# Swin blocks of a four-layer kernel: one pair of banks for scores and transposes, own banks for the MLP, a new order of all parts, and the maxima subtracted by POOL

## The chip, the cores and the metric

The kernel runs on one core of one Trainium2 chip. A core has TensorE (PE, with its weight loads shown as PEld), VectorE (DVE), ScalarE (ACT), GpSimd (POOL) and SyncE (SP, which here only issues transfers). The metric is the device time of one execution in microseconds. Before the change the median of three runs is 6295.87 us (6292.12 to 6301.31).

## The reference

The input is 8 images of 64 channels and 64x64 pixels, float32. Four layers follow one another: an attention over all 4096 pixels (softmax over the keys) with residual, a second one with the softmax over the queries, two Swin blocks, and an adaptive 9x9 blur with instance normalisation. The change touches only the Swin layer:

```
t = layernorm(x)                                   # over 64 channels, once, before both blocks
for shift in (0, 4):                               # the two blocks
    h = layernorm(t); roll by -shift; cut into 8x8 windows (64 tokens each)
    q, k, v = h @ qkv_w + qkv_b                    # 8 heads of 8 channels
    p = softmax(q k^T * 8**-0.5 + relative bias (+ mask if shifted))
    t = t + (p v) @ proj_w + proj_b                # windows back, roll back
    t = t + gelu(layernorm(t) @ fc1_w + fc1_b) @ fc2_w + fc2_b
```

## The kernel before

`_swin` runs once for each block: `w0` (not shifted, with the extra layernorm "pe" in front, so `LA` is 2) and `w1` (shifted, `LA` is 1). A block works through 32 chunks (8 images, 4 chunks each). A chunk is 16 windows, two channel halves of 64 partitions side by side, 512 columns; it has 4 quads of 4 windows, so there are 128 quads in a block. Both blocks have one program per engine, and each is a loop over `steps()`: for iteration `it` and step `u` (0 to 3), quad `n = it * 4 + u`. Nothing plans the order at run time; each engine does its parts in the order written, and semaphores hold it.

Four chunks and three quads are in work at once. In step `n` TensorE makes `scores(n+1)`, `transposes(n)` and `products(n-1)`; around them stand the parts of chunk `a = it+1` (layernorms, q and k, v) and of chunk `c = it-1` (`turn_o`, `projection`, layernorm, `hidden`), and `second_layer` of chunk `f = it-2`.

Softmax of a quad: `scores` (PE, L1230) into PSUM tile `s_ps`; `add_bias` (DVE, L1102) reads it and writes `p`; `maxima` (DVE, L1107) takes the negated maximum for each row and head into `nmx`; `subtract` (DVE, L1112) adds `nmx` to `p`; `exponentials` (ACT, L1021); `transposes` (PE, L1239) into PSUM tile `pt_ps`; `transposed` (ACT, L1027) copies them to `pt`; `products` (PE, L1254); `outputs` (DVE, L1122 and L1124) divides by the sums. `p`, `nmx` and `kb` have two buffers; `pt` has one. `keys` (POOL, L980) makes `kb`, the keys masked for each head, two quads ahead.

A layernorm has 3 PE parts (`mean` L1199, `square_sums` L1205, `spread` L1215) with DVE `centre` (L1087), ACT `squares` (L1001), ACT `variance` (L1005), POOL `power` (L969), DVE `normal` (L1091) and ACT `scaled` (L1016) between them; it uses column block 0 of `lin_a` for chunk `a` and `lin_c` for chunk `c`. `query_key` (L1273), `values` (L1282), `turn_o` (L1291), `projection` (L1299), `hidden` (L1313) and `second_layer` (L1318) are the linear layers; `key_query` (L1140, L1143), DVE `values` (L1151), `turned` (L1032), `residual` (L1136), `gelu` (L1038) and `finished` (L1132) take their results out of PSUM.

All 8 PSUM banks are used: `lin_a` 2, `lin_c` 1, `s_ps` 2, `pt_ps` 2, `o_ps` 1. The MLP has none of its own: `hidden` writes `lin_c` and `lin_a[:, 1]`, `second_layer` writes `lin_c`, and `turn_o` waits until `finished` has read it.

## Time and profile before

| what | value |
|---|---|
| median of three runs | 6295.87 us |
| the profiled execution, its own time | 6290.16 us |
| its span | 6288.4 us |
| PE busy | 5703.6 us (91%), mean granted clock 0.942 |
| DVE, ACT, POOL busy | 4560.6 us (73%), 3941.7 us (63%), 2135.9 us (34%) |
| scores of `w0`: first start | 3736.6 us |
| scores of `w1`: last start | 5832.2 us |

The Swin layer is thus about a third of the span. Mean durations there, from the view that groups instructions by line over 4000 to 4600 us, in us: DVE `add_bias` 1.225, `maxima` 1.213, `outputs` 0.250 + 0.291, `normal` and `centre` 0.688, `finished` 0.750, `residual` 0.742, `key_query` 0.743 + 0.740, `values` 4 of 0.420; ACT `exponentials` 1.051, `transposed` 1.024, `squares` 0.630, `scaled` 0.814, `turned` 0.597, `gelu` 0.687 + 0.681, a table load 1.283 (one before the first `gelu` and one before the next `exponentials`), `variance` 0.168. 

How to read a timeline row: start and duration in us, engine, line, operation, tile written <- tiles read, shapes, how many instructions were merged; in brackets how long the engine had been idle before, and what ended the wait. A float32 matmul leaves more than one record. "PEclk" is the TensorE clock that was granted, 1.00 being the 2.4 GHz level and 0.50 the 1.2 GHz level.

### The profile page before, as it was taken

Reading aid. Unit: us, or ns where it says so; the run is one execution under the profiler, and the core shown is the slowest. Engines: PE = TensorE matmul, PEld = TensorE weight load, DVE = VectorE, ACT = ScalarE, POOL = GpSimd, SP = SyncE. Lnnn points to the kernel's source line nnn. Section 1 sums busy time; section 2 is a strip of 40 time slices with the busy share of each in tenths; the row PEclk is TensorE's granted clock in tenths of the full one; section 3 lists DMA queues with packets and bytes.
Section 4 is the critical chain, followed back from the end, with each engine's and each line's share of the span. In section 5 each row is a group of like instructions: output and inputs, shape, how many; then the busy total and the mean of one; then the engine's idle time right before and its main releaser. Section 6 shows DMA issues by size and latency. Waiting matters only on the chain. (4 is left out here: it accounts for less than half of the span.)

```text
span 6288.4 us, 106006 instructions
## 1 busy us (share of the span) xinstructions
PE 5703.6 (91%) x42656; PEld 2512.2 (40%) x42656; DVE 4560.6 (73%) x7037; ACT 3941.7 (63%) x4349; POOL 2135.9 (34%) x2004
## 2 busy tenths in 40 slices
PE   7999999999999969999999979999997888888566
PEld 2222222222222212222222236666664566666355
DVE  6666666666666549999999957777775777777477
ACT  4777777777777747777777744455453455555465
POOL 2566566656666621112112112222221222222000
PEclk9999999999999979999999989898987999999688
DMA  1110101101010021111111000000001011111243
GB/s 33 23 26 16 31 9 33 24 16 33 8 26 16 9 46 34 24 38 38 38 38 31 14 19 17 15 18 17 16 18 26 14 18 20 20 19 15 73 119 92
DMA packets 214410, 179.00 MB, mean 28 GB/s; under 512 B 175713, under 2 KB 178529, under 8 KB 204705
## 3 DMA queue, kind: packets, MB, share of 16 engines
q1 hardware_dynamic: 213920, 172.23, 12.4%
q8 instruction: 338, 5.54, 0.4%
q14 instruction: 152, 1.24, 0.1%
HBM read 112.78 MB, written 47.71 MB: 26 GB/s over the span
## 5 line engine op out<-in xcount | busy, mean ns | idle before, releaser
L214 POOL TENSOR_TENSOR a_sum_p<-a_sum_p,a_p 128x512 f32<-128x512 f32 x960 | 1233.3, 1285 | 731.4 <-ACT a_p L265 729.4
L265 ACT ACTIVATE a_p<-a_s_ps 128x1024 f32<-128x1024 f32 x1024 | 1044.1, 1020 | 434.5 <-PE a_s_ps L460 427.6
L714 DVE TENSOR_SCALAR_CACHE_REDUCE a_p<-a_s_ps 128x1024 f32<-128x1024 f32 x1024 | 1212.8, 1222 | 69.6 <-PE a_s_ps L778 39.6
L680 ACT ACTIVATE a_p<-a_p,a_nrow 128x4096 f32<-128x4096 f32 x256 | 949.8, 3711 | 412.7 <-DVE a_nrow L717 412.7
L473 PE MATMUL a_acc<-a_p,a_vt 128*64 128x512 f32 x4096 | 1104.2, 617 | 0.6 <-ACT a_accs L251 0.6
L790 PE MATMUL a_acc<-a_p,a_vs 128*64 128x512 f32 x4096 | 1001.0, 610 | 1.1 <-ACT a_res L687 0.5
L345 DVE TENSOR_SCALAR_CACHE_REDUCE a_srow<-a_s_ps 128x1024 f32<-128x1024 f32 x512 | 626.4, 1223 | 345.7 <-PE a_s_ps L448 345.7
L355 DVE TENSOR_REDUCE a_mparts<-a_s_ps 128x1 f32<-128x1024 f32 x512 | 626.2, 1223 | 239.0 <-PE a_s_ps L448 239.0
L969 POOL TENSOR_TENSOR w_rstd<-w_var,w_minus_half 128x8 f32<-128x8 f32 x160 | 275.8, 1724 | 1386.8 <-ACT w_var L1005 1386.8
L448 PE MATMUL a_s_ps<-a_ks,a_qs 96*128 96x512 f16 x2048 | 627.2, 388 | 17.6 <-DMA a_ks<-a_hb 12.9
L460 PE MATMUL a_s_ps<-a_qs,a_ks 97*128 97x512 f16 x2048 | 620.7, 385 | 2.6 <-DMA a_qs<-a_mrow 2.1
L1027 ACT ACTIVATE w_pt<-w_pt_ps 128x1024 f32<-128x1024 f32 x256 | 262.2, 1024 | 537.9 <-PE w_pt_ps L1239 530.9
L273 ACT ACTIVATE a_srow<-a_srow,a_zb 128x1024 f32<-128x1024 f32 x512 | 583.2, 1139 | 13.8 <-DVE a_zb L353 13.8
L642 POOL TENSOR_TENSOR a_rz<-a_z,a_minus_one 128x1 f32<-128x1 f32 x256 | 141.1, 551 | 1125.1 <-ACT a_p L680 1125.1
L1102 DVE TENSOR_TENSOR w_p<-w_s_ps,w_bias 128x1024 f32<-128x1024 f32 x256 | 313.4, 1224 | 170.2 <-PE w_s_ps L1230 167.8
L460 PEld LDWEIGHTS a_s_ps<-a_qs,a_ks 97*128 97x128 f16 x2048 | 119.0, 98 | 791.9 <-issue 698.5
L790 PEld LDWEIGHTS a_acc<-a_p,a_vs 128*64 128x64 f32 x4096 | 251.2, 137 | 416.4 <-issue 414.1
L778 PE MATMUL a_s_ps<-a_qs,a_ks 32*128 32x512 f16 x2048 | 372.4, 390 | 42.4 <-DMA a_ks<-a_packed 20.3
L473 PEld LDWEIGHTS a_acc<-a_p,a_vt 128*64 128x64 f32 x4096 | 202.6, 134 | 435.8 <-issue 423.0
L980 POOL TENSOR_TENSOR w_kb<-w_k,w_hmask 128x512 f32<-128x512 f32 x256 | 265.1, 1046 | 243.3 <-PE w_s_ps L1230 191.9
L1239 PE MATMUL w_pt_ps<-w_ident,w_p 128*128 128x128 f32 x2048 | 324.8, 310 | 6.8 <-ACT w_p L1021 6.8
L778 PEld LDWEIGHTS a_s_ps<-a_qs,a_ks 32*128 32x128 f16 x2048 | 95.4, 91 | 579.6 <-DVE a_p L714 500.1
(170 smaller groups left out, 7732.3 us busy)
## 6 DMA issues: line engine op xcount, KB each, us to landing
bl_s<-bl_drow SPq DMA_DIRECT2D x8, 2048.0 KB, 7.4
a_xa<-x SPq DMA_DIRECT2D x8, 1024.0 KB, 7.6
a_xr<-x SPq DMA_DIRECT2D x16, 512.0 KB, 6.7
a_rden<-a_rrow SPq DMA_DIRECT2D x64, 128.0 KB, 2.9
after_attention<-a_res SPq DMA_DIRECT2D x64, 128.0 KB, 2.4
a_xa<-after_attention SPq DMA_DIRECT2D x8, 1024.0 KB, 7.6
a_xr<-after_attention SPq DMA_DIRECT2D x16, 512.0 KB, 8.5
a_qs<-a_packed SPq DMA_DIRECT2D x32, 256.0 KB, 4.6
```

Of the source, the lines that this page charges most:

```text
L214: e.tensor_tensor(sum_p[:, y], sum_p[:, y], p[:, kt % NP, CH:UQ], ALU.add).then_inc(addp_done, 1)
L265: e.activation(p[:, kt % NP], s_ps[:, slot_b(kt)].rearrange("p a n -> p (a n)"), ACT.Exp).then_inc(exp_done, 1)
L273: e.activation(row, row, ACT.Exp, bias=zb[:, g % 2, t:t + 1], accum_out=zp[:, g % 2, t, c:c + 1])\
L345: e.tensor_scalar(srow[:, (g * ZT + t) % 2, c], piece, 1.0, None, ALU.mult, ALU.max, accum_out=mparts[:, y, t, c:c + 1]).then_inc(max_done, 1)
L355: e.reduce_max(mparts[:, y, t, c:c + 1], piece, AXX).then_inc(max_done, 1)
L448: ins = e.matmul(s_ps[:, slot_a(a), j], qs[0:96, y, q:q + 128], ks[0:96, y, k:k + CH], start=True, stop=True)
L460: ins = e.matmul(s_ps[:, slot_b(kt), j], ks[:, y, kt * 128:kt * 128 + 128], qs[:, y, q + j * CH:q + j * CH + CH], start=True, stop=True)
L473: ins = e.matmul(acc[64 * j:64 * j + 64, :], vt[:, y, kt], p[:, kt % NP, j * CH:j * CH + CH], start=kt == 0, stop=kt == KT - 1)
L680: e.activation(p[:, s], p[:, s], ACT.Exp, bias=nrow[:, s:s + 1], accum_out=z[:, s:s + 1]).then_inc(exp_done, 1)
L714: e.tensor_scalar(p[:, s, c * PW:c * PW + PW], s_ps[:, c % 2].rearrange("p a n -> p (a n)"), 1.0, None, ALU.mult, ALU.max, accum_out=nm[:, ...
L778: ins = e.matmul(s_ps[:, c % 2, j], ks[r:r + 32, y, k:k + 128], qs[r:r + 32, y, n:n + CH], start=True, stop=True)
L790: ins = e.matmul(acc[64 * h:64 * h + 64, b], vs[:, s], p[:, s, n * CH:n * CH + CH], start=kt == 0, stop=kt == KT - 1)
```

## The change

- PSUM: `s_ps` and `pt_ps` become one tile `sp` of two banks, for scores and for transposes by turns. So `scores(n)` waits for `pt_done` (quad n-2 copied out by ACT), and `transposes(n)` for `add_bias(n+1)`. The two banks that come free are `lin_f`, for `hidden` and `second_layer`; `turn_o` no longer waits for `finished`, but `residual` and `hidden` do.
- `subtract` moves from DVE to POOL, as the same instruction on the same tiles; a semaphore `less_done` releases `exponentials`.
- The order within the steps is new on all four engines; `steps()` begins one iteration earlier and yields chunk `b = it+2`, whose `first_mean`, `centre` and `squares` (block `w0` only) now stand in step 3. `spread`, `power` and `variance` of chunk `c` move beside those of chunk `a`; `gelu` stands at the head of ACT's step 3; DVE takes `values` in two halves. The orders after, for each step, with the parts in brackets in `w0` only:

```
PE  u0 scores products [square_sums] transposes second_layer turn_o [spread]
    u1 scores projection products mean(a) third_mean transposes square_sums(a) square_sums(c)
    u2 scores products spread(a) spread(c) transposes query_key hidden
    u3 scores values products transposes [first_mean(b)]
DVE u0 add_bias outputs maxima [normal] finished
    u1 add_bias residual maxima outputs centre(a) centre(c)
    u2 add_bias maxima normal(a) normal(c) outputs key_query
    u3 add_bias values(1) maxima outputs [centre(b)] values(0)
ACT u0 [variance] transposed turned [scaled] exponentials
    u1 squares(a) squares(c) transposed variance(a) variance(c) exponentials
    u2 scaled(a) scaled(c) transposed exponentials
    u3 gelu transposed [squares(b)] exponentials
POOL u0 keys [power] subtract      u1 keys subtract power(a) power(c)
     u2 subtract keys              u3 keys subtract
```

The diff, cut:

```diff
         lin_a = ps("lin_a", [128, 2, CH])
         lin_c = ps("lin_c", [128, CH])
-        s_ps = ps("s_ps", [128, 2, CH])
-        pt_ps = ps("pt_ps", [128, 2, CH])
+        lin_f = ps("lin_f", [128, 2, CH])
+        sp = ps("sp", [128, 2, CH])
         o_ps = ps("o_ps", [128, CH])
...
-            for it in range(-1, NCHUNK + 2):
+            for it in range(-2, NCHUNK + 2):
                 for u in range(NQ):
-                    yield it, u, chunk(it + 1), chunk(it - 1), chunk(it - 2)
+                    yield it, u, chunk(it + 1), chunk(it + 2), chunk(it - 1), chunk(it - 2)
...
-            for it, u, a, c, f in steps():
+            def subtract(n):
+                e.wait_ge(soft_done, n * 2 + 2)
+                e.tensor_tensor(p[:, n % 2].rearrange("p (h m) -> p h m", m=WT), p[:, n % 2].rearrange("p (h m) -> p h m", m=WT),
+                                nmx[:, n % 2].unsqueeze(2).broadcast_to([128, 16, WT]), ALU.add).then_inc(less_done, 1)
+
+            for it, u, a, b, c, f in steps():
                 n = it * NQ + u
-                if u == 2 and c is not None:
-                    power(1, c)
-                if quad(n + 2):
+                if u != 2 and quad(n + 2):
                     keys(n + 2)
                 if u == 0 and a is not None and LA == 2:
                     power(0, a * LA)
+                if quad(n + 1):
+                    subtract(n + 1)
+                if u == 2 and quad(n + 2):
+                    keys(n + 2)
                 if u == 1 and a is not None:
                     power(0, a * LA + LA - 1)
+                if u == 1 and c is not None:
+                    power(1, c)
...
             def exponentials(n):
-                e.wait_ge(soft_done, n * 3 + 3)
+                e.wait_ge(less_done, n + 1)
...
-                e.activation(pt[:].rearrange("p g r a n -> p (g r a n)"), pt_ps[:].rearrange("p g n -> p (g n)"), ACT.Copy)\
+                e.activation(pt[:].rearrange("p g r a n -> p (g r a n)"), sp[:].rearrange("p g n -> p (g n)"), ACT.Copy)\
...
-                    e.activation(g[:, h], lin_a[:, 1] if h else lin_c[:], ACT.Gelu, bias=col("fc1_b")).then_inc(g_done, 1)
-
-            for it, u, a, c, f in steps():
+                    e.activation(g[:, h], lin_f[:, h], ACT.Gelu, bias=col("fc1_b")).then_inc(g_done, 1)
+
+            for it, u, a, b, c, f in steps():
                 n = it * NQ + u
                 has_a, has_c = a is not None, c is not None
                 if u == 0 and has_a and LA == 2:
-                    squares(0, a * LA)
                     variance(0, a * LA)
                 if u == 1 and has_a:
                     squares(0, a * LA + LA - 1)
                 if u == 1 and has_c:
                     squares(1, c)
-                if u == 1 and has_a:
-                    variance(0, a * LA + LA - 1)
                 if u == 2 and has_a:
                     scaled(0, a * LA + LA - 1, "norm1", a)
                 if u == 2 and has_c:
-                    variance(1, c)
+                    scaled(1, c, "norm2", c)
+                if u == 3 and has_c:
+                    gelu(c)
                 if quad(n):
                     transposed(n)
                 if u == 0 and has_c:
                     turned(c)
                 if u == 0 and has_a and LA == 2:
                     scaled(0, a * LA, "pe", a)
-                if u == 2 and has_c:
-                    scaled(1, c, "norm2", c)
+                if u == 1 and has_a:
+                    variance(0, a * LA + LA - 1)
+                if u == 1 and has_c:
+                    variance(1, c)
+                if u == 3 and b is not None and LA == 2:
+                    squares(0, b * LA)
                 if quad(n + 1):
                     exponentials(n + 1)
-                if u == 3 and has_c:
-                    gelu(c)
...
-                                s_ps[:].rearrange("p g (r x) -> p g r x", r=2), b, ALU.add).then_inc(soft_done, 1)
+                                sp[:].rearrange("p g (r x) -> p g r x", r=2), b, ALU.add).then_inc(soft_done, 1)
 
             def maxima(n):
-                e.wait_ge(soft_done, n * 3 + 1)
+                e.wait_ge(soft_done, n * 2 + 1)
+                if n >= 2:
+                    e.wait_ge(less_done, n - 1)
                 e.reduce_max(nmx[:, n % 2], p[:, n % 2].rearrange("p (h m) -> p h m", m=WT), AXX, negate=True)\
                     .then_inc(soft_done, 1)
-
-            def subtract(n):
-                e.wait_ge(soft_done, n * 3 + 2)
-                e.tensor_tensor(p[:, n % 2].rearrange("p (h m) -> p h m", m=WT), p[:, n % 2].rearrange("p (h m) -> p h m", m=WT),
-                                nmx[:, n % 2].unsqueeze(2).broadcast_to([128, 16, WT]), ALU.add).then_inc(soft_done, 1)
...
-                e.scalar_tensor_tensor(xo[:, f % 2], lin_c[:], col("fc2_b"), x2[:], ALU.add, ALU.add).then_inc(xo_done, 1)
+                e.scalar_tensor_tensor(xo[:, f % 2], lin_f[:, 0], col("fc2_b"), x2[:], ALU.add, ALU.add).then_inc(xo_done, 1)
...
                 e.wait_ge(proj_ps, c + 1)
+                if c:
+                    e.wait_ge(xo_done, c)
...
-            def values(a):
-                for h in range(2):
-                    e.wait_ge(v_ps, a * 2 + h + 1)
-                    for par in range(2):
-                        r = slice(64 * par, 64 * par + 64)
...
+            def values(a, h):
+                e.wait_ge(v_ps, a * 2 + 2 - h)
...
+            for it, u, a, b, c, f in steps():
                 n = it * NQ + u
                 has_a, has_c = a is not None, c is not None
-                if u == 0 and has_a and LA == 2:
-                    e.wait_ge(x_loaded[a % NC], (a // NC + 1) * 16 * XD)
-                    centre(0, a * LA, x[:, a % NC])
                 if quad(n + 1):
                     add_bias(n + 1)
+                if u == 0 and quad(n - 1):
+                    outputs(n - 1)
                 if u == 1 and has_c:
                     residual(c)
+                if u == 3 and has_a:
+                    values(a, 1)
+                if quad(n + 1):
+                    maxima(n + 1)
+                if u in (1, 3) and quad(n - 1):
+                    outputs(n - 1)
                 if u == 1 and has_a:
-                    e.wait_ge(x_loaded[a % NC], (a // NC + 1) * 16 * XD)
+                    if LA == 1:
+                        e.wait_ge(x_loaded[a % NC], (a // NC + 1) * 16 * XD)
                     centre(0, a * LA + LA - 1, t[:, a % NC])
+                if u == 1 and has_c:
+                    centre(1, c, x2[:])
                 if u == 2 and has_a:
                     normal(0, a * LA + LA - 1)
-                if u == 3 and has_a:
-                    values(a)
-                if u == 0 and quad(n - 1):
+                if u == 2 and has_c:
+                    normal(1, c)
+                if u == 2 and quad(n - 1):
                     outputs(n - 1)
-                if quad(n + 1):
-                    maxima(n + 1)
+                if u == 2 and has_a:
+                    key_query(a)
+                if u == 0 and has_a and LA == 2:
+                    normal(0, a * LA)
                 if u == 0 and f is not None:
                     finished(f)
-                if u and quad(n - 1):
-                    outputs(n - 1)
-                if u == 1 and has_c:
-                    centre(1, c, x2[:])
-                if quad(n + 1):
-                    subtract(n + 1)
-                if u == 0 and has_a and LA == 2:
-                    normal(0, a * LA)
-                if u == 2 and has_a:
-                    key_query(a)
-                if u == 2 and has_c:
-                    normal(1, c)
+                if u == 3 and b is not None and LA == 2:
+                    e.wait_ge(x_loaded[b % NC], (b // NC + 1) * 16 * XD)
+                    centre(0, b * LA, x[:, b % NC])
+                if u == 3 and has_a:
+                    values(a, 0)
...
-                if n:
-                    e.wait_ge(soft_done, (n - 1) * 3 + 1)
+                if n == 1:
+                    e.wait_ge(soft_done, 1)
+                if n >= 2:
+                    e.wait_ge(pt_done, n - 1)
...
-                            ins = e.matmul(s_ps[64 * h:64 * h + 64, hg, r * 256:r * 256 + 256], q[rows, m % 2, n % NQ * 2 + r],
+                            ins = e.matmul(sp[64 * h:64 * h + 64, hg, r * 256:r * 256 + 256], q[rows, m % 2, n % NQ * 2 + r],
...
                 e.wait_ge(e_done, n + 1)
-                if n:
-                    e.wait_ge(pt_done, n)
+                e.wait_ge(soft_done, min(n + 1, NQUAD - 1) * 2 + 1)
...
-                    ins = e.transpose(pt_ps[:, a // 4, a % 4 * 128:a % 4 * 128 + 128], p[:, n % 2, a * 128:a * 128 + 128],
+                    ins = e.transpose(sp[:, a // 4, a % 4 * 128:a % 4 * 128 + 128], p[:, n % 2, a * 128:a * 128 + 128],
...
                 if a:
-                    e.wait_ge(v_done, a * 4)
+                    e.wait_ge(v_done, a * 4 - (2 if LA == 2 else 0))
...
             def query_key(a):
-                e.wait_ge(norms_done[0], 3 * LA * (a + 1))
-                if a >= 3:
-                    e.wait_ge(g_done, a * 2 - 4)
+                e.wait_ge(norms_done[0], 3 * LA * a + 3 * LA)
+                if a:
+                    e.wait_ge(v_done, a * 4)
...
-                for h in range(2):
+                for h in (1, 0):
...
                 e.wait_ge(out_done, c * 8 + 8)
-                if c:
-                    e.wait_ge(xo_done, c)
...
                 e.wait_ge(norms_done[1], c * 3 + 3)
-                e.wait_ge(v_done, min(c * 4 + 12, NCHUNK * 4))
+                if c:
+                    e.wait_ge(xo_done, c)
                 for h in range(2):
                     r = slice(64 * h, 64 * h + 64)
-                    e.matmul(lin_a[:, 1] if h else lin_c[:], w1[r], h2[r], start=True, stop=True).then_inc(fc1_ps, 1)
+                    e.matmul(lin_f[:, h], w1[r], h2[r], start=True, stop=True).then_inc(fc1_ps, 1)
...
-                    ins = e.matmul(lin_c[64 * h:64 * h + 64], w2[:], g[:, h], start=True, stop=True)
+                    ins = e.matmul(lin_f[64 * h:64 * h + 64, 0], w2[:], g[:, h], start=True, stop=True)
...
-            for it, u, a, c, f in steps():
+            for it, u, a, b, c, f in steps():
                 n = it * NQ + u
                 has_a, has_c = a is not None, c is not None
-                if u == 0 and has_a and LA == 2:
-                    first_mean(a)
                 if quad(n + 1):
                     scores(n + 1)
                 if u == 1 and has_c:
                     projection(c)
-                if u == 1 and has_a:
-                    if LA == 2:
-                        second_mean(a)
-                    else:
-                        first_mean(a)
-                if u == 2 and has_a:
-                    spread(0, a * LA + LA - 1)
                 if u == 3 and has_a:
                     values(a)
                 if quad(n - 1):
                     products(n - 1)
                 if u == 0 and has_a and LA == 2:
                     square_sums(0, a * LA)
+                if u == 1 and has_a:
+                    if LA == 2:
+                        second_mean(a)
+                    else:
+                        first_mean(a)
                 if u == 1 and has_c:
                     third_mean(c)
+                if u == 2 and has_a:
+                    spread(0, a * LA + LA - 1)
                 if u == 2 and has_c:
-                    square_sums(1, c)
+                    spread(1, c)
+                if quad(n):
+                    transposes(n)
                 if u == 0 and f is not None:
                     second_layer(f)
+                if u == 0 and has_c:
+                    turn_o(c)
+                if u == 0 and has_a and LA == 2:
+                    spread(0, a * LA)
                 if u == 1 and has_a:
                     square_sums(0, a * LA + LA - 1)
+                if u == 1 and has_c:
+                    square_sums(1, c)
                 if u == 2 and has_a:
                     query_key(a)
-                if quad(n):
-                    transposes(n)
-                if u == 0 and has_a and LA == 2:
-                    spread(0, a * LA)
-                if u == 0 and has_c:
-                    turn_o(c)
                 if u == 2 and has_c:
-                    spread(1, c)
-                if u == 3 and has_c:
                     hidden(c)
+                if u == 3 and b is not None and LA == 2:
+                    first_mean(b)
...
```

## Rows read from the trace of the kernel before

**Rows 1.** Windows within blocks w0, then w1: busy us (instructions) by engine, granted clock.
```profile
4000.00:4600.00 600.00, 547.21 (x6851) 377.87 (x6850) 429.81 (x598) 298.13 (x384) 163.17 (x125) 0.90 0.07 17
5000.00:5600.00 600.00, 528.58 (x7171) 367.15 (x7171) 455.31 (x634) 309.33 (x378) 149.90 (x119) 0.95 0.14 19
```

**Rows 2.** Timeline of PE over one chunk of block w0.
```profile
4201.35 1.09 PE L1215 MATMUL w_lin_a<-w_ident,w_rstd 128*64 128x128 f32 x16 [0.85 <-POOL w_rstd L969]
4202.27 1.06 PE L1254 MATMUL w_o_ps<-w_v,w_pt 128*64 128x18 f32 x32
4203.27 1.05 PE L1205 MATMUL w_lin_c<-w_half_w,w_sq 128*128 128x2 f32 x8
4204.18 1.96 PE L1273 MATMUL w_lin_a<-w_hw,w_wqk 128*128 128x512 f32 x4
4205.98 1.04 PE L1239 MATMUL w_pt_ps<-w_ident,w_p 128*128 128x128 f32 x8
4206.95 1.09 PE L1215 MATMUL w_lin_c<-w_ident,w_rstd 128*64 128x128 f32 x16
4207.97 1.09 PE L1230 MATMUL w_s_ps<-w_kb,w_q 32*64 32x256 f32 x16
4208.99 1.91 PE L1282 MATMUL w_lin_a<-w_wv,w_hw 64*64 64x64 f32 x64
4210.83 1.11 PE L1254 MATMUL w_o_ps<-w_v,w_pt 128*64 128x18 f32 x32
...
4212.90 0.69 PE L1313 MATMUL w_lin_c<-w_h,w_w 64*128 64x512 f32 x1
...
4215.02 1.09 PE L1230 MATMUL w_s_ps<-w_kb,w_q 32*64 32x256 f32 x16
4216.04 1.11 PE L1254 MATMUL w_o_ps<-w_v,w_pt 128*64 128x18 f32 x32
4219.28 1.87 PE L1205 MATMUL w_lin_a<-w_half_w,w_sq 128*128 128x2 f32 x8 [2.13 <-ACT w_sq L1001]
4221.08 1.98 PE L1318 MATMUL w_lin_c<-w_g,w_w 128*64 128x512 f32 x4
4222.99 1.97 PE L1239 MATMUL w_pt_ps<-w_ident,w_p 128*128 128x128 f32 x8
4224.89 1.23 PE L1215 MATMUL w_lin_a<-w_ident,w_rstd 128*64 128x128 f32 x16
4226.05 0.66 PE L1291 MATMUL w_lin_c<-w_ident,w_o 128*128 128x128 f32 x4
4226.63 1.09 PE L1230 MATMUL w_s_ps<-w_kb,w_q 32*64 32x256 f32 x16
...
4228.67 1.12 PE L1199 MATMUL w_lin_a<-w_t,w_mean_w 128*128 128x512 f32 x2
4229.72 1.11 PE L1254 MATMUL w_o_ps<-w_v,w_pt 128*64 128x18 f32 x32
...
4235.48 0.77 PE L1215 MATMUL w_lin_a<-w_ident,w_rstd 128*64 128x128 f32 x10 [0.85 <-POOL w_rstd L969]
```

**Rows 3.** Timeline of PE over one chunk of block w1.
```profile
5200.64 1.09 PE L1215 MATMUL w_lin_a<-w_ident,w_rstd 128*64 128x128 f32 x16 [0.85 <-POOL w_rstd L969]
...
5218.06 1.60 PE L1318 MATMUL w_lin_c<-w_g,w_w 128*64 128x512 f32 x4 [2.67 <-ACT w_g L1038]
...
5231.00 1.09 PE L1215 MATMUL w_lin_a<-w_ident,w_rstd 128*64 128x128 f32 x16 [0.85 <-POOL w_rstd L969]
```

**Rows 4.** Groups by line, POOL, whole trace: count | busy us, mean ns | idle.
```profile
L214 POOL TENSOR_TENSOR a_sum_p<-a_sum_p,a_p 128x512 f32<-128x512 f32 x960 | 1233.3, 1285 | 731.4 <-ACT a_p L265 729.4
...
L635 POOL TENSOR_TENSOR a_lb<-a_raw,a_hb 128x1024 f16<-128x1024 f32 x8 | 17.1, 2140 | 38.1 <-ACT a_hb L673 38.1
```

**Rows 5.** One line each: ns min/median/max, first and last start.
```profile
L980 POOL TENSOR_TENSOR w_kb<-w_k,w_hmask x256: 1039/1042/1837, 3734.8 to 5818.7; 128x512 f32<-128x512 f32 x128
...
L1112 DVE TENSOR_TENSOR w_p<-w_p,w_nmx x256: 1211/1215/1391, 3744.1 to 5835.6; 128x1024 f32<-128x1024 f32 x128
```

More of the change, by code:

```diff
@@ L901, in _swin @@
         qk_ps, qk_done, v_ps, v_done = [sem(n) for n in ("qk_ps", "qk_done", "v_ps", "v_done")]
-        kb_done, s_done, soft_done, e_done, tp_done, pt_done, pv_done, out_done = [
-            sem(n) for n in ("kb_done", "s_done", "soft_done", "e_done", "tp_done", "pt_done", "pv_done", "out_done")]
+        kb_done, s_done, soft_done, less_done, e_done, tp_done, pt_done, pv_done, out_done = [
+            sem(n) for n in ("kb_done", "s_done", "soft_done", "less_done", "e_done", "tp_done", "pt_done", "pv_done", "out_done")]
         ot_ps, ot_done, proj_ps, x2_done, fc1_ps, g_done, fc2_ps, xo_done = [
@@ L1144, in key_query @@
                     .then_inc(qk_done, 1)
-            def values(a):
-                for h in range(2):
-                    e.wait_ge(v_ps, a * 2 + h + 1)
-                    for par in range(2):
-                        r = slice(64 * par, 64 * par + 64)
-                        e.tensor_tensor(
-                            v[r, a % 2, h, :, :, par, 0:HD],
-                            lin_a[r, 1 - h].rearrange("p (w a b d) -> p w a b d", w=NW, b=2, d=HD)[:, :, :, par],
-                            vb[r].rearrange("p (a b d) -> p a b d", b=2, d=HD)[:, :, par].unsqueeze(1)
-                            .broadcast_to([64, NW, 4, HD]), ALU.add).then_inc(v_done, 1)
@@ L1157, in _ @@
-            for it, u, a, c, f in steps():
+            def values(a, h):
+                e.wait_ge(v_ps, a * 2 + 2 - h)
+                for par in range(2):
+                    r = slice(64 * par, 64 * par + 64)
+                    e.tensor_tensor(
+                        v[r, a % 2, h, :, :, par, 0:HD],
+                        lin_a[r, 1 - h].rearrange("p (w a b d) -> p w a b d", w=NW, b=2, d=HD)[:, :, :, par],
+                        vb[r].rearrange("p (a b d) -> p a b d", b=2, d=HD)[:, :, par].unsqueeze(1)
+                        .broadcast_to([64, NW, 4, HD]), ALU.add).then_inc(v_done, 1)
@@ L1317, in second_layer @@
                 for h in range(2):
-                    ins = e.matmul(lin_c[64 * h:64 * h + 64], w2[:], g[:, h], start=True, stop=True)
+                    ins = e.matmul(lin_f[64 * h:64 * h + 64, 0], w2[:], g[:, h], start=True, stop=True)
                 ins.then_inc(fc2_ps, 1)
-            for it, u, a, c, f in steps():
+            for it, u, a, b, c, f in steps():
                 n = it * NQ + u
                 has_a, has_c = a is not None, c is not None
-                if u == 0 and has_a and LA == 2:
-                    first_mean(a)
                 if quad(n + 1):
```

## Prediction

> **What bounds the kernel now.** I read four views in this order: the page's busy shares, windows inside the two Swin blocks, the PE timeline over one chunk, and the groups by line. The change touches the Swin layer alone, so the rest of the span stays. In the windows PE is busy 547.21 of 600 us in w0 and 528.58 in w1, DVE 429.81 and 455.31, ACT about half, POOL 163.17 and 149.90 [rows 1]. PE is the fullest, but two things show that it isn't simply the bound: 9 to 12% of idle time, and a granted clock of 0.90 and 0.95.
>
> The PE timeline says where that goes. The reader is to see a period and its slots. A chunk of w0 takes 4235.48 - 4201.35 = 34.13 us [rows 2], one of w1 5231.00 - 5200.64 = 30.36 us [rows 3], and there are 32 in each block. The slots, start to next start at full clock [rows 2]: scores 1.02, products and transposes of a quad together 2.07, square_sums 0.91, query_key 1.80, values 1.84, spread 0.92 (1.02 once), mean 1.05, hidden 2.12 - 1.05 = 1.07, turn_o 0.58, projection 2.04 - 1.02 = 1.02, and second_layer 0.95, half of the 1.91 it takes at the low clock. Per chunk of w0: 4 x 1.02 + 4 x 2.07 + 3 x 1.05 + 1.07 + 3 x 0.91 + 2.86 + 1.80 + 1.84 + 0.95 + 0.58 + 1.02 = 28.4 us. In w1 one mean, one square_sums and one spread fall away: 25.5 us.
>
> So w0 loses 5.7 us in a chunk. PE stands idle 2.13 us before square_sums of the next chunk, because `squares` sits in ACT's queue behind `exponentials`, a table load and both `gelu`. After that wait the clock is at its 1.2 GHz level: square_sums 1.80 for 0.91, second_layer 1.91 for 0.95, transposes 1.90 for 1.03, spread 1.16 for 0.92, together 2.95 us. A third loss is 0.85 us of waiting for `power`. The three make 5.9, near enough to 5.7. w1 loses 4.9: 2.67 us idle before second_layer (waiting for `gelu`), 0.85 for `power`, the rest the low clock after the long wait.
>
> **The change part by part.** *Subtraction on POOL.* DVE loses 4 x 1.215 us per chunk [rows 5]. It had time to spare, so this counts only through chains. POOL gains 4 x S. The trace has no such instruction on POOL. From below: two times the 1.042 of `keys` gives 2.08 [rows 5]. From above: two times the add of 512 columns, 1.285, gives 2.57 [rows 4]. The nearest row is the 1024-column one with two inputs, 2.14 [rows 4]; I take S = 2.2. POOL worked 163.17 x 34.13/600 = 9.3 us per chunk [rows 1] and then works 9.3 + 8.8 = 18 of 30 us.
>
> `keys` has a median of 1.042 us and a maximum of 1.837, the old DVE `subtract` 1.215 and 1.391 [rows 5]: the two disturb each other now and then. The Trainium skill (SBUF — State Buffer, Who interferes with whom) says that a DVE instruction with two SBUF inputs and a GpSimd instruction that reads SBUF exclude each other. By that rule the trace agrees, and the new kernel has no DVE instruction of this kind left in its loop, so S would hold undisturbed. The skill's page GPSIMD Engine Reference, Elementwise — side-by-side cycle accounting, has 4497 ns for 2048 columns; half of it is an estimate of 2.25, with which the sum would be the same.
>
> *Shared banks.* `scores(n+2)` now waits until ACT has copied quad n. The cycle scores, add_bias, transposes, copy costs 1.1 + 1.3 + 1.1 + 1.05 = 4.6 us against 6 to 8 in a step: it fits, if ACT comes to the copy in time. Behind a waiting `scores` on PE stands all the rest, so this is the wait to watch.
>
> *New order, w0.* I laid the parts out, each engine in its new order, a part starting when its engine is free and its inputs are there (0.05 us for a handover; start to end from the table of mean durations, `power` 1.7). Times are from the start of step 0, in the steady state:
> - Step 0: scores 0, products 1.02, square_sums 2.07 (its squares ended at 1.4, so the 2.13 us wait is gone). Transposes must wait for `exponentials` of the last step: ACT has squares to 1.43, table load to 2.73, exp to 3.78. PE idles 0.9 and transposes at 3.88, then second_layer 4.9, turn_o 5.85, spread 6.44 (power ended 5.8). The step ends at 7.29.
> - Step 1: scores, projection (turned at 7.15), products, second mean at 10.38 (its input at 9.13), third mean, transposes 12.45. DVE is behind: normal to 8.3, finished 8.95, add_bias 10.1, residual 10.8, maxima 11.95, outputs 12.4, both centres 13.7. square_sums wait 0.33 and end at 15.55. ACT copies the transposes at 15.4, 0.15 before the next scores ask for it.
> - Step 2: POOL did the subtraction 12.0 to 14.2, then the powers from 15.65 to 17.35 and 19.0. scores 15.55, products, spread(a) 17.6, 0.6 idle, spread(c) 19.05, transposes 19.9, query_key 20.9, hidden 22.75 (its input at 21.75), end 23.8. q is written at 23.6, kb at 23.85.
> - Step 3: scores 23.9, values, products, transposes 27.8, first mean 28.8 to 29.85. gelu ran on ACT from 23.8 to 26.4 under values and products; the copy ends at 29.9 and releases the next scores.
>
> That is 29.95 us. I take a period of 30.0, which is 4.13 less than 34.13. No idle time is over 0.93 us, and the old timeline keeps its clock after the 0.85 us wait [rows 2], so I count the 2.95 us as gone.
>
> *New order, w1.* The same way, without the bracketed parts. Step 0: scores 0, products, transposes 2.5 (exp of the last step ended 2.3), second_layer, turn_o, end 5.05. Step 1: third mean ends 10.2, transposes 11.2, square_sums end 13.05, the copy at 12.85. Step 2: 0.5 idle before spread(c), end 21.2. Step 3: scores, values, products, transposes end 26.15; the copy ends at 27.3 and the next scores wait for it, 1.15 us. The period is 27.3, 3.06 less than 30.36. The binding wait is now the shared pair of banks, no longer `gelu`.
>
> *The rest.* The first load of ACT's gelu table stays one per chunk. SP's loads are issued on `x2_done` as before, more than a chunk ahead of the earlier first mean; they cost nothing, and if that cover went, one would cost a few us once. `residual` waits for `finished`, which DVE issued a step earlier: nothing. Fill and drain have a subtraction of 2.2 for 1.2 in their chains: under 5 us for both blocks.
>
> Sum: 32 x 4.13 + 32 x 3.06 = 132 + 98 = 230 us. The profiled execution took 6290 us, 6 us under the median of the three and within their spread. 6290 - 230 = **6060 us**.
>
> **The rivals.**
> *A, the copy comes late.* By my layout the copies in steps 1 to 3 have 0.15, 1.1 and no slack, and ACT has squares, scaled and gelu written ahead of them. If the layers' chains are 1 us longer than I have them in two steps of each chunk, it costs 2 us in each: 6060 + 64 x 2 = 6188. For it: slack of 0.15. Against: the durations vary by a few ns.
> *B, the clock still falls.* The 1.15 us gap of w1 and the 0.93 of w0 lie between the 0.85 after which the clock stayed and the 2.13 after which it was low. If they do as the latter, 2.95 us in w0 and 1.4 in w1 come back: 32 x 4.35 = 139, 6199.
> *C, PE alone sets the time.* Were all waits covered, 32 x (34.13 - 28.4) + 32 x (30.36 - 25.5) = 339: 5951. Against: the three waits named above follow from orders that are fixed.
> *D, slower: POOL's subtraction.* Its place is between `maxima` and `exponentials`, with `power` and `keys` queued behind it. The layout bears S = 3.6 in w0 (step 1, where `power(a)` comes next) and 3.0 in w1 (step 3). Beyond, at S = 5, w0 loses 1.4 in step 1, 1.3 in step 2 (`keys`), 0.6 in step 3, 3.3 in all; w1 1.2 + 1.6 + 2.0 = 4.8. 32 x 8.1 = 259, more than the 230: 6319. The change of sign is near S = 4.8, twice the bounds above. For it speaks only that no row has this broadcast at this size.
> *E, the change doesn't do what it says:* the order written isn't what sets the time, gains stay under 12 us. Against it stand the named waits, which the order makes.
>
> **How the numbers follow.** My forecast 0.70, A 0.10, B 0.08, C (also halfway to it, under 6000) 0.06, D 0.04, E 0.02. The layout may be off by about 0.9 us a chunk, 60 us in all, to either side: 6000 to 6120; with the near part of A and B the range of 8 in 10 is 6000 to 6140. A measurement of this kernel tells about 0.2% (12 us) from no change. Faster by over 0.2%: 0.94 (forecast, A, B, C); within: 0.02 (E); slower: 0.04 (D).
>
> **What would show it.** Right: distance between the same row of two chunks 30.0 in w0 and 27.3 in w1; granted clock in the windows near 1.00; the subtraction on POOL 2.1 to 2.6; `square_sums` of step 0 without a long wait; PE's largest waits before scores of step 0 (on ACT's copy) and before transposes of step 0 (on exp). Wrong: a clock still below 0.95; waits of scores on the copy in steps 1 and 2; a POOL subtraction over 3.6; or a time of attention or blur that moves.

## The result, and the profile after

The changed kernel takes 6249.1 us, median of four runs (6236.65 to 6258.28), against 6293.99 us before (also four runs): a ratio of 0.9926, 95% interval 0.9914 to 0.9938. It is faster by 45 us, where 230 were forecast. The profiled execution took 6236.65 us, the fastest of the four. The page of the changed kernel, its span, its shares and the row of the granted clock in 40 slices:

```profile
span 6234.8 us, 106230 instructions
...
PE 5761.4 (92%) x42656; PEld 2600.4 (42%) x42656; DVE 4267.6 (68%) x6781; ACT 3927.3 (63%) x4349; POOL 2597.6 (42%) x2260
...
PEclk9999999999999979999999988899997888888787
```

DVE has lost 293 us of work against the page before and POOL has gained 462, as planned. But PE is *more* busy with the same 42656 matmuls, 5761.4 for 5703.6 us, and its clock is lower. The windows within the two Swin blocks, as [rows 1], from the changed kernel (the last three numbers are the granted clock, the DMA share and GB/s):

```profile
4000.00:4600.00 600.00, 577.48 (x7247) 417.59 (x7245) 366.50 (x558) 312.63 (x410) 308.46 (x205) 0.90 0.08 18
5000.00:5600.00 600.00, 567.66 (x7146) 406.60 (x7143) 363.00 (x548) 298.62 (x369) 288.59 (x194) 0.86 0.13 19
```

PE is now busy 96% of w0 and 95% of w1: the waits went. In w0 the clock stayed at 0.90, and in w1 it fell from 0.95 to 0.86. The period, from the row of `finished` of successive chunks, timeline of DVE, first in w0 and then in w1:

```profile
4200.66 0.74 DVE L1140 SCALAR_TENSOR_TENSOR w_xo<-w_lin_f,w_cols,w_x 128x512 f32<-128x512 f32 x1
...
4231.50 0.74 DVE L1140 SCALAR_TENSOR_TENSOR w_xo<-w_lin_f,w_cols,w_x 128x512 f32<-128x512 f32 x1
...
4265.47 0.75 DVE L1140 SCALAR_TENSOR_TENSOR w_xo<-w_lin_f,w_cols,w_x 128x512 f32<-128x512 f32 x1
```

```profile
5194.14 0.75 DVE L1140 SCALAR_TENSOR_TENSOR w_xo<-w_lin_f,w_cols,w_x 128x512 f32<-128x512 f32 x1 [0.66 <-PE w_lin_f L1330]
...
5227.01 0.75 DVE L1140 SCALAR_TENSOR_TENSOR w_xo<-w_lin_f,w_cols,w_x 128x512 f32<-128x512 f32 x1 [1.78 <-PE w_lin_f L1330]
...
5255.57 0.75 DVE L1140 SCALAR_TENSOR_TENSOR w_xo<-w_lin_f,w_cols,w_x 128x512 f32<-128x512 f32 x1 [0.65 <-PE w_lin_f L1330]
```

Chunks of w0 take 30.84 or 33.97 us in no fixed order, those of w1 32.87 and 28.56 by turns. From 3842.66 to 4712.85 us 27 chunks of w0 take 32.23 each, from 4887.11 to 5779.97 us 29 of w1 take 30.79. Before, they took 34.13 in w0, and in w1 30.21 on average over its 29 ([rows 3] is one of 30.36). If all 32 chunks of each block went like these, w0 gained 32 x 1.9 = 61 us, and w1 lost 32 x 0.58 = 19: 42 of the 45 us.

Where it went is to be seen in PE's timeline over steps 1 and 2 of w0, in the changed kernel:

```profile
4204.69 1.04 PE L1252 MATMUL w_sp<-w_ident,w_p 128*128 128x128 f32 x8
4206.12 1.05 PE L1217 MATMUL w_lin_a<-w_half_w,w_sq 128*128 128x2 f32 x8 [0.40 <-ACT w_sq L1011]
4207.04 1.03 PE L1217 MATMUL w_lin_c<-w_half_w,w_sq 128*128 128x2 f32 x8
4208.00 1.09 PE L1244 MATMUL w_sp<-w_kb,w_q 32*64 32x256 f32 x16
4209.02 1.67 PE L1267 MATMUL w_o_ps<-w_v,w_pt 128*64 128x18 f32 x32
4210.51 1.96 PE L1227 MATMUL w_lin_a<-w_ident,w_rstd 128*64 128x128 f32 x16
4212.25 1.29 PE L1227 MATMUL w_lin_c<-w_ident,w_rstd 128*64 128x128 f32 x16
4213.48 1.09 PE L1252 MATMUL w_sp<-w_ident,w_p 128*128 128x128 f32 x8
```

Up to 4208.00 each group takes what it took in [rows 2]. The products from 4209.02 take 1.49 us to the next start instead of 1.0, spread 1.74 instead of 0.92. The granted clock of the two stretches:

```profile
4206.00:4209.20 3.20, 3.08 (x38) 2.55 (x40) 0.04 (x2) 2.74 (x6) 1.78 (x2) 1.00 0.02 7
4209.40:4212.60 3.20, 3.20 (x46) 3.20 (x45) 2.29 (x3) 0.00 (x0) 2.45 (x2) 0.50 0.00 0
```

The clock is at the 2.4 GHz level in the first and at 1.2 GHz in the second. This drop from one level to the other is called a fall below. Ahead of it PE had been busy 3.08 of 3.20 us, with two groups of square_sums side by side. The first window begins inside the wait of 0.40 us and holds only 0.12 of it. The same place of w1 has a shorter wait, 0.18 us, and there all 9.10 us before the fall can be counted:

```profile
5227.50:5236.60 9.10, 8.91 (x109) 6.31 (x110) 5.04 (x9) 4.87 (x8) 4.17 (x3) 1.00 0.43 59
5237.00:5240.60 3.60, 3.60 (x48) 3.60 (x48) 2.62 (x3) 0.10 (x1) 2.85 (x2) 0.56 0.00 0
```

In the old kernel the fall had followed 2.13 us of idleness. The Trainium skill (TensorE: Matmul & The Clock Gate, What's actually happening) says that the chip lowers PE's clock when the engine has not been busy. This trace differs as far as the busy time of the profile goes: a busy PE lost its clock.

The second place is step 0, in some of the chunks. In w1, changed kernel, PE, one chunk with the fall and the next without:

```profile
5217.37 1.09 PE L1252 MATMUL w_sp<-w_ident,w_p 128*128 128x128 f32 x8
5219.66 1.98 PE L1244 MATMUL w_sp<-w_kb,w_q 32*64 32x256 f32 x16 [1.21 <-ACT w_pt L1037]
5221.58 1.90 PE L1267 MATMUL w_o_ps<-w_v,w_pt 128*64 128x18 f32 x32
5223.41 1.97 PE L1252 MATMUL w_sp<-w_ident,w_p 128*128 128x128 f32 x8
...
5248.63 1.09 PE L1252 MATMUL w_sp<-w_ident,w_p 128*128 128x128 f32 x8
5250.93 1.09 PE L1244 MATMUL w_sp<-w_kb,w_q 32*64 32x256 f32 x16 [1.20 <-ACT w_pt L1037]
5251.95 1.11 PE L1267 MATMUL w_o_ps<-w_v,w_pt 128*64 128x18 f32 x32
```

The wait for ACT's copy is 1.21 us, then scores, products and transposes take 1.9 us each. The next chunk has nearly the same wait and its scores take 1.02. What decides between them no row shows. In w0 the fall of step 0 comes behind square_sums and a wait of 0.42 us for `exponentials`.

### The profile page after: what moved, and what is told of

It is laid out like the page before. It is cut to its first block and busy times, and to the rows that moved or that the text cites. A ratio compares the mean times of both kernels' runs of the same rounds, so it can differ in the third digit from the quotient of the medians.

```text
span 6234.8 us, 106230 instructions
## 1 busy us (share of the span) xinstructions
PE 5761.4 (92%) x42656; PEld 2600.4 (42%) x42656; DVE 4267.6 (68%) x6781; ACT 3927.3 (63%) x4349; POOL 2597.6 (42%) x2260
## 5 line engine op out<-in xcount | busy, mean ns | idle before, releaser
L987 POOL TENSOR_TENSOR w_p<-w_p,w_nmx 128x1024 f32<-128x1024 f32 x256 | 486.6, 1901 | 634.2 <-DVE w_nmx L1120 634.2
L1113 DVE TENSOR_TENSOR w_p<-w_sp,w_bias 128x1024 f32<-128x1024 f32 x256 | 313.2, 1224 | 407.2 <-PE w_sp L1244 406.2
L1037 ACT ACTIVATE w_pt<-w_sp 128x1024 f32<-128x1024 f32 x256 | 259.8, 1015 | 310.3 <-PE w_sp L1252 310.1
L970 POOL TENSOR_TENSOR w_rstd<-w_var,w_minus_half 128x8 f32<-128x8 f32 x160 | 260.6, 1640 | 263.5 <-ACT w_var L1015 263.5
L1244 PE MATMUL w_sp<-w_kb,w_q 32*64 32x256 f32 x4096 | 307.3, 417 | 57.6 <-ACT w_pt L1037 50.9
```

Of the source, the lines that this page charges most:

```text
L987: e.tensor_tensor(p[:, n % 2].rearrange("p (h m) -> p h m", m=WT), p[:, n % 2].rearrange("p (h m) -> p h m", m=WT), nmx[:, n % 2].unsqueez ...
```

## The experiments

All of them compare with the changed kernel unless they say otherwise. "Period" is the time between `finished` of two chunks, and the ratios are to the kernel before.

**More columns for square_sums, the same time on PE.** The four matmuls of `square_sums` have the squares as weights and stream two columns. The columns that are streamed are those of the other operand. Streaming the whole of `mean_w` gives the same two sums 64 times.

```
-  ins = e.matmul(bank[:, 2 * a:2 * a + 2], sq[:, st, a * 128:a * 128 + 128], half_w[:], ...)
+  ins = e.matmul(bank[:, 128 * a:128 * a + 128], sq[:, st, a * 128:a * 128 + 128], mean_w[:], ...)
   # variance reads columns 0, 64, 128, ... instead of 0 to 7
```

> The changed kernel, with the square_sums matmuls streaming 128 columns (mean_w) instead of 2 (half_w); variance reads every 64th column. Same arithmetic, same waits, nearly the same PE time. Theory 1 (the clock falls after stretches in which PE is busy but streams few columns, such as the two square_sums of step 1 side by side): the fall after step 1 goes, periods go from 32.2 and 30.7 us (means of w0 and w1) to about 30.8 and 28.5, so 6249 - 32 x 1.4 - 32 x 2.2 = about 6135 us. Theory 2 (idle waits make it fall): nothing changes, 6240 to 6260. Theory 3 (the clock is not what ate the gain, waits of the new order are): nothing changes either, and where the clock rises the period stays.

Measured: 6086.11 us, ratio to the kernel before 0.9675 (0.9659 to 0.9691). The period of w0 is 29.77 in nearly every chunk, that of w1 27.49 in three of four chunks and 30.22 in the fourth. The same place of w0 as above, in this kernel:

```profile
4199.94 1.16 PE L1218 MATMUL w_lin_a<-w_mean_w,w_sq 128*128 128x128 f32 x8 [0.40 <-ACT w_sq L1011]
4200.94 1.06 PE L1218 MATMUL w_lin_c<-w_mean_w,w_sq 128*128 128x128 f32 x8
4201.93 1.09 PE L1245 MATMUL w_sp<-w_kb,w_q 32*64 32x256 f32 x16
4202.95 1.11 PE L1268 MATMUL w_o_ps<-w_v,w_pt 128*64 128x18 f32 x32
4203.90 1.07 PE L1228 MATMUL w_lin_a<-w_ident,w_rstd 128*64 128x128 f32 x16
4204.85 1.09 PE L1228 MATMUL w_lin_c<-w_ident,w_rstd 128*64 128x128 f32 x16
```

A group of square_sums now takes 1.0 us instead of 0.91 to 0.96, the 0.40 us wait is still there, and products and spread behind it take 0.95 each. No wait was filled and 163 us came back, so theory 2 doesn't explain these falls, and theory 3 is out. It was more than theory 1 had said, because the falls in step 0 of w0, where a group of square_sums stands too, went as well. The chunks of 30.22 us in w1 show that wide sums alone don't end every fall there.

**Idle time filled.** 

```
+  def filler(k):
+      for _ in range(k):
+          e.matmul(lin_f[:, 1, 0:128], mean_w[:], ident[:], start=True, stop=True)   # nobody reads it
```

The fillers write the MLP's bank, so in this run and the others that use `lin_f` PE also waits in step 0 until `gelu` has read it.

> The changed kernel, with idle time of PE filled by matmuls of 128 columns whose result nobody reads: in w0 three before the transposes of step 0 and two before the square_sums of step 1, in w1 five before the scores of step 0 and one before the square_sums of step 1. Theory 2 (idle waits): all falls go, periods 30.0 and 27.3, about 6080 us. Theory 1 (few columns): the falls in step 0 go, because the filling also streams columns, those after step 1 stay or come less often: 6120 to 6200. Theory 3: no gain, 6245 to 6290.

Measured: 6105.66 us (ratio 0.9704, 0.9689 to 0.9718). In w1 the period is 27.39 in all chunks but one. In w0 it is 29.81 in most, 32.6 in about every fourth and in between in a few. Filling the waits thus helps as well, but leaves falls in w0, most of them behind the two groups of square_sums. One of these, from the windows of this run, the first up to the products behind them:

```profile
4113.00:4128.80 15.80, 15.80 (x194) 11.58 (x186) 9.34 (x15) 9.43 (x14) 8.31 (x6) 1.00 0.15 35
4129.20:4132.80 3.60, 3.60 (x52) 3.60 (x50) 2.89 (x3) 0.00 (x0) 2.85 (x2) 0.53 0.00 0
```

Here the clock fell behind 15.80 us in which the profile shows no wait of PE, so this fall did not come from idle time. The time is 14 us under the range of theory 1 and 26 above what theory 2 had. Since a filler both ends idle time and streams columns, this run can't say which of the two made the other falls go.

> Both of the above. Theories 1 and 2: clock at the 2.4 GHz level throughout, periods 30.0 and 27.3 us as the layout by hand had them, about 6070 us. Theory 3: the clock may rise but the time stays above 6200 us.

Measured: 6077.49 us (0.9659, 0.9644 to 0.9673), clock 1.00 in both windows, periods 29.91 and 27.50.

**The kernel before, its long wait filled** (eight matmuls into `pt_ps`, behind `products` of step 0).

> The kernel before, with eight such matmuls after products in step 0, where PE stood idle for 2.13 us (w0) or 2.67 us (w1). If the low clock cost it the 2.95 and about 1.4 us per chunk that I read from its trace, w0 comes to 31.2 and w1 to 29.0 us a chunk: 6294 - 32 x 2.95 - 32 x 1.3 = about 6158 us, and half of what the change was to bring was to be had in the old order. If the clock of the old kernel doesn't hang on that wait, no change, 6285 to 6310 us.

Measured: 6202.18 us (0.9858, 0.9844 to 0.9873), periods mostly 31.43 and 28.95. Its windows:

```profile
4000.00:4600.00 600.00, 580.93 (x7648) 411.99 (x7645) 457.44 (x640) 321.47 (x416) 193.19 (x133) 0.99 0.08 18
5000.00:5600.00 600.00, 567.86 (x7684) 400.66 (x7682) 465.98 (x649) 318.03 (x388) 154.79 (x121) 0.98 0.14 20
```

The old order too gives back most of what the low clock cost: 92 us, 44 less than expected, since some chunks of 33.13 and 34.74 us are left in w0 and of 30.64 in w1. It prices the old order near full clock.

**How many columns.** 32 instead of 128, and 8.

```
+  ins = e.matmul(bank[:, 32 * a:32 * a + 32], sq[...], mean_w[:, 0:128:4], ...)     # 32
+  ins = e.matmul(bank[:, 8 * a:8 * a + 8], sq[...], mean_w[:, 0:128:16], ...)       # 8
```

> The changed kernel, with square_sums streaming 32 columns instead of 2 (128 in the wide run, 6086 us). Theory 1 (streamed columns decide): 32 columns are a fifth to a quarter of the way, so some falls stay, between the two, 6100 to 6220 us. Rival (that matmuls of 2 columns are special, for instance because their writes or their reading by ACT differ): as good as 128, 6080 to 6095 us, or as bad as 2, 6249.

> The changed kernel, with square_sums streaming 8 columns instead of 2; 32 and 128 gave 6089.5 and 6086 us, 2 gave 6249. Theory 1 (how much PE streams in a stretch decides, with a threshold between 2 and 32 columns): still low after step 1, 6180 to 6249 us, or already clear, 6085 to 6110. Rival (only the 2-column form is special): 6080 to 6095 us.

Measured: 6089.52 us with 32 (0.967, 0.9656 to 0.9685), 6227.9 us with 8 (0.9909, 0.9887 to 0.9931). With 8 the periods of w0 are 30.84 and 33.98 again. That 32 would do as well as 128 I had not expected: it lies below my range, where the rival had put it. That 8 does nearly as badly as 2 rules out this rival, that the 2-column form is a case of its own.

**Where the columns stand.** Three matmuls of 128 columns are added to step 1 beside the 2-column square_sums: behind both, between them, or ahead of both.

```
   square_sums(0, a * LA + LA - 1)
   square_sums(1, c)
+  filler(3)                            # behind; in the other two between or ahead
```

> The changed kernel with its 2-column square_sums, and three matmuls of 128 columns whose result nobody reads behind them in step 1, where PE is not idle: they add work of 0.6 us a chunk and fill no wait. Theory 1 (columns in a stretch): the falls after step 1 go or come seldom, periods near 30.5 and 28.1 less the falls after the waits of step 0: 6100 to 6180 us. Rival (the 2-column form itself makes the clock fall): clock as before, and 0.6 x 64 = 38 us more, about 6290. Theory 2 (idle waits): the same 6290.

> The changed kernel with 2-column square_sums, the three matmuls of 128 columns now ahead of both square_sums of step 1, where 0.4 us of them fill the wait. Theory 1 in its narrower form (what PE streams in the stretch in which the level is decided counts, and columns that come after it help nothing): falls after step 1 become rarer than in the run with the three behind them (6319 us), 6130 to 6230 us. If the 2-column form itself makes the clock fall wherever other work stands: as there, 6280 to 6320 us.

> The same three matmuls between the two square_sums of step 1, which fill no wait and only break the run of few columns: 0.6 x 64 = 38 us of added work. Theory 1, narrower form: the falls after step 1 go or become rarer, 6130 to 6240 us. The form itself: 6280 to 6320 us.

Measured: behind 6318.88 us (1.0044, 1.003 to 1.0059), between 6255.7 us (0.9935, 0.9921 to 0.995), ahead 6150.97 us (0.977, 0.9753 to 0.9786). The same work costs 70 us in one place and brings 98 in another. My expectation for the first, 6100 to 6180, was wrong, and the time came out above even the 6290 of its rivals. Its timeline:

```profile
4222.80 1.05 PE L1217 MATMUL w_lin_a<-w_half_w,w_sq 128*128 128x2 f32 x8 [0.40 <-ACT w_sq L1011]
4223.72 1.03 PE L1217 MATMUL w_lin_c<-w_half_w,w_sq 128*128 128x2 f32 x8
4224.61 0.91 PE L1233 MATMUL w_lin_f<-w_ident,w_mean_w 128*128 128x128 f32 x6
4225.45 1.98 PE L1248 MATMUL w_sp<-w_kb,w_q 32*64 32x256 f32 x16
```

The clock is still full during the three matmuls (0.84 us to the next start for 6 records) and low from the scores that follow. They made the step longer and did not stop the fall: at 0.84 us a chunk they are 54 us of work in 64 chunks, not the 38 that I had counted. The run with the three between them missed its range by 16 us; it costs only 7 us more than the changed kernel, though the added work is the same. With the matmuls ahead, 98 us came back, so the 2-column form does not bring the fall wherever it stands. But there they also fill the wait before square_sums, and this run doesn't separate what filling it gave from what the place gave. Nor does the sum of columns decide alone: in w1, where square_sums stand in step 1 alone, 32 columns instead of 2 add 240 and bring its mean period from 30.79 to 27.81 us, and these three matmuls add 384 and give 28.81 ahead, 30.88 between and 31.51 behind.

**The subtraction back on DVE**, with wide sums and filled waits, and in the changed kernel as it is.

```
   # DVE, behind maxima (and outputs in steps 1 and 3)
+  if quad(n + 1):
+      subtract(n + 1)
```

> The kernel with wide square_sums and filled waits (6077 us), with the subtraction given back to DVE, right after outputs in steps 1 and 3 and after maxima in steps 0 and 2. The clock is near full in both, so it prices the move to POOL alone. If the chains behind maxima matter as in my layout (both centres of step 1 and q/k of step 2 come 1.2 us later): +2.3 us a chunk in w0, +1.5 in w1, about 6200 us. If the move to POOL brought nothing: 6070 to 6085 us.

> The changed kernel as it is (6249 us), subtraction back on DVE, nothing done for the clock. If the clock were not in play it would lose the same as in the run at full clock, to 6350. If the clock eats or gives back what the order gains, the difference is another one and may have either sign: 6200 to 6350 us.

Measured: 6239.02 us (0.9911, 0.9896 to 0.9926), 161.5 more than the 6077.49 with POOL, periods 32.31 and 29.89, so 2.4 more in each block; and 6406.37 us (1.0174, 1.0159 to 1.0189), 157 more than the changed kernel. Both are dearer than I had written (6200, and 6350 at most): w1 lost as much as w0, not 1.5. PE's waits of w0, 4000 to 4600 us, with the subtraction on DVE:

```profile
PE w_lin_a L1291 <- ACT w_hw L1020: 24.8, 18, 1.4
PE w_lin_a L1218 <- ACT w_sq L1004: 20.6, 19, 1.1
PE w_sp L1249 <- ACT w_pt L1031: 6.2, 18, 0.3
```

and in its counterpart of 6077.49 us, with it on POOL:

```profile
PE w_sp L1249 <- ACT w_pt L1038: 7.1, 20, 0.5
```

The numbers are us in total, times, and the longest. query_key (L1291 in the first list) waits up to 1.4 us for the chain over DVE, and square_sums up to 1.1 beyond its fillers; with the subtraction on POOL neither waits. The new order needs the subtraction off DVE: on DVE and near full clock it is slower (32.31 and 29.89) than the old order (31.43 and 28.95).

**The subtraction on POOL in the old order.**

> The kernel before, with the subtraction alone moved to POOL (1.90 us there in the changed kernel's trace, 1.2 on DVE). In the old order the wait that sets the end is squares behind exp and gelu on ACT; exp starts after the subtraction, which starts 0.5 us earlier and takes 0.7 longer. Theory: within 20 us of 6294. If DVE's load was the hidden bound of the old order, it gains 1 to 2 us a chunk: 6190 to 6240 us.

Measured: 6307.41 us, ratio 1.0021 (1.0012 to 1.0031), the period of w0 34.13 as before. Within its range; alone, the move brings nothing and costs 13 us. It was not tried in the old order with the long wait filled.

**Wide sums in the kernel before.**

> The kernel before, with 128-column square_sums. Its low clock follows the idle 2.13 or 2.67 us of step 0; the square_sums stand behind that wait, and singly. Theory 1: the stretch with the wait streams too little whatever square_sums do, so little changes, 6230 to 6300 us. If the square_sums were the cause there too, it would gain as the new order did, to about 6170 us.

Measured: 6286.25 us, ratio 0.9991 (0.9981 to 1.0000), within the range of theory 1, but partly by luck. The period of w0 fell from 34.13 to 33.2 and that of w1 rose from 30.21 to about 31.0, which nearly cancel; the theory had named neither. In w0 the fall still follows the wait of 2.13 us, but it is shorter: from square_sums to the start of turn_o PE takes 4240.53 - 4234.81 = 5.72 us in this run, for 6.77 in [rows 2]. In both blocks a new wait for `power` stands in step 2, which is of w0 here:

```profile
4222.47 1.09 PE L1216 MATMUL w_lin_c<-w_ident,w_rstd 128*64 128x128 f32 x16 [0.46 <-POOL w_rstd L969]
```

So few columns were not what brought the old kernel's fall, yet they had a part in its length. Why `power` comes later was not looked into.

**The best version:** wide sums in both blocks, filled waits in w1 alone.

> The changed kernel with 128-column square_sums in both blocks, and filled waits in w1 alone (in w0 the filling cost 0.14 us a chunk where the wide sums had already kept the clock): 32 x 0.14 = 4.5 us under the 6077 of both: about 6073 us.

Measured: 6070.35 us (6067.22 to 6071.64), ratio 0.9648 (0.9633 to 0.9662). Its windows:

```profile
4000.00:4600.00 600.00, 576.06 (x7864) 399.90 (x7864) 392.31 (x603) 338.30 (x446) 331.95 (x222) 1.00 0.08 19
5000.00:5600.00 600.00, 586.29 (x8156) 418.71 (x8158) 398.89 (x610) 334.64 (x416) 326.13 (x220) 1.00 0.14 20
```

It beats both kernels, by 3.5% and by 2.9%.

## Why the prediction was wrong

*PE's slots and the two losses of the old kernel*: right in size. Filled, the old kernel came to 31.43 and 28.95 us in most chunks, 2.70 and 1.26 less, where the low clock was put at 2.95 and about 1.4.

*The subtraction on POOL*: a little high. The rows of the subtraction and of `keys` in the changed kernel, min/median/max in ns:

```profile
L987 POOL TENSOR_TENSOR w_p<-w_p,w_nmx x256: 1898/1901/1907, 3740.8 to 5791.1; 128x1024 f32<-128x1024 f32 x128
...
L981 POOL TENSOR_TENSOR w_kb<-w_k,w_hmask x256: 1037/1039/1042, 3734.9 to 5780.1; 128x512 f32<-128x512 f32 x128
```

1.90 us for an S of 2.2, and below my lower end of 2.08: two times `keys` probably counted its fixed part twice, which no run tests. The estimate of 2.25 from the Trainium skill (GPSIMD Engine Reference, Elementwise — side-by-side cycle accounting) was higher still. `keys` no longer goes beyond 1.042, where [rows 5] had 1.837: the disturbance went with DVE's instruction of two SBUF inputs. That it was this instruction and not the order, three runs show: `keys` with the subtraction on DVE in the new order (filled, then as it is), and with it on POOL in the old order:

```profile
L981 POOL TENSOR_TENSOR w_kb<-w_k,w_hmask x256: 1037/1039/1702, 3733.7 to 5764.8; 128x512 f32<-128x512 f32 x128
L981 POOL TENSOR_TENSOR w_kb<-w_k,w_hmask x256: 1037/1039/1796, 3732.6 to 5941.5; 128x512 f32<-128x512 f32 x128
L980 POOL TENSOR_TENSOR w_kb<-w_k,w_hmask x256: 1037/1041/1045, 3734.6 to 5840.4; 128x512 f32<-128x512 f32 x128
```

With that the rule of the Trainium skill (SBUF — State Buffer, Who interferes with whom) agrees.

*The new order, w0 and w1*: right, with some luck in w0. The layout by hand, for a full clock, gave 29.95 and 27.3 us; 29.77 and 27.49 were measured once the clock held. Most waits stood where it put them: scores for the copy in w1 1.21 us for 1.15, transposes of step 0 for exp 0.42 for 0.9, square_sums of step 1 0.40 for 0.33. But the 0.6 us before spread(c) were not there, and scores of w0 waited 0.34 us for the copy of step 3 where I had 0.1 at most. Such errors cancel in the period. The copies of steps 1 and 2 were never late, so rival A did not happen.

*The step that failed* is the sentence "No idle time is over 0.93 us, and the old timeline keeps its clock after the 0.85 us wait [rows 2], so I count the 2.95 us as gone." The sum needed the same of w1. It took idle time for the cause of the low clock because the one fall per chunk that the old timeline shows followed idle time. The new order has hardly any, and puts two square_sums side by side in step 1 (they had been in steps 1 and 2) and one between products and a wait in step 0. Its clock fell there, and the prediction's own sign of being wrong, a clock still below 0.95, came true with 0.90 and 0.86. More columns in square_sums, at the same waits, removed most of the falls. The price, in mean periods against those with the clock up: 32.23 - 29.77 = 2.46 us a chunk in w0 and 30.79 - 27.49 = 3.30 in w1, 32 x 5.76 = 184 us; 6249 - 184 = 6065, where the best version has 6070. Against the forecast of 6060, which was for a full clock, that is nearly all of the difference of 189 us.

*Rival B* named the clock, but for the waits and at 139 us at most; it cost 184. I had given it 0.08. I had bounded a loss of clock by what the old order lost, and nothing in a new order keeps it to that: w1 lost more than before.

*The change's gain with its clock kept up* was 34.13 - 29.77 and 30.21 - 27.49, 32 x 7.08 = 227 us for the 230 forecast. Against the old order near full clock it is 1.66 and 1.46, 100 us; the other 127 were to come from the clock alone. Within the new order the move to POOL carries all of the 100 and more, since without it the new order loses; in the old order it brought nothing, so as far as these runs go it is worth something only together with the order. Neither the shared banks nor the MLP's own banks were tried apart from the order; the visible price of sharing is the wait for the copy in step 0, 1.2 us in w1 and 0.34 in w0.

## What to carry to other kernels

When a forecast counts on a higher clock of PE, it must say what PE will be doing ahead of each place, busy or not, and keep a case for a clock that falls elsewhere. Read the granted clock in windows of a few us around each group that takes twice its usual time, before and after. Where matmuls stream few columns, try giving them more at the same PE time; here one changed operand was worth 163 us, more than three times what the whole reordering had brought.

## What was not expected of the hardware

- PE's clock fell to the 1.2 GHz level right behind 15.80 us in which PE was busy all the time by the profile (waits filled, w0), and behind 8.91 of 9.10 us in w1 of the changed kernel.
- A float32 group of four 128x128 weight loads took 0.91 to 0.96 us with 2 columns each and 1.0 us with 128.
- 128 or 32 columns in square_sums gave 6086 and 6089.5 us, 8 or 2 gave 6228 and 6249.
- The same three matmuls ahead of, between and behind the square_sums gave 6151, 6256 and 6319 us. How much of the gain of the first is the wait that it fills is open.
- With one order and nearly the same waits, chunks of w0 took 30.84 or 33.97 us. What decides which is open.
